# A decoder layer on eight cores: another order of the projections, and the attention pipeline shifted by a slot

## The edit

The projections are made in the order V first half, Q first half, V second half, Q second half, K. The second V half is now the one whose first products wait bank by bank (`v_rest`). VectorE and ScalarE empty the first two V banks ahead of the context codes, and the first Q half is rotated between the V halves. The x tiles lie in other memory, so the loads of chunks 3 and 4 wait for nothing; chunk 3 is loaded ahead of the first context tiles, and chunks 5 to 8 ahead of the last two. In the attention all lags grow by one slot (`NORM_LAG` by two), so that pairs of scores fall on odd slots; the turned output tiles of the first five groups go to a score bank and no longer to a key bank, and two waits move with them. There are 47 slots in place of 45, the first six of the eight output pieces stand one slot later and the last two by two.

```diff
-PROJ = [(kind, h, i) for kind in "vqk" for h in range(2) for i in range(2)]
+PROJ = [(kind, h, i) for kind, h in (("v", 0), ("q", 0), ("v", 1), ("q", 1), ("k", 0), ("k", 1)) for i in range(2)]
 K0 = 8
...
 QUARTERS = 4
-SCORE_LAG, TURN_LAG, AV_LAG = 6, 8, 9
-SUM_LAG, NORM_LAG = 13, 14
-HIGH_SLOT = ((O0 + 1, 8), (O0 + 2, 16), (O0 + 3, 24), (NATT, 32), (NATT + 1, 37))
-OUT_SLOT = [17, 21, 25, 29, 33, 37, 40, 44]
+SCORE_LAG, TURN_LAG, AV_LAG = 7, 9, 10
+SUM_LAG, NORM_LAG = 14, 16
+HIGH_SLOT = ((O0 + 1, 8), (O0 + 2, 16), (O0 + 3, 24), (NATT, 34), (NATT + 1, 39))
+OUT_SLOT = [18, 22, 26, 30, 34, 38, 42, 46]
 TWO_BANKS = 26
...
 UNITS = [(0, 0), (0, 1), (1, 0), (1, 1), (0, 2), (0, 3), (1, 2), (1, 3)]
-UNITS += [(c, t) for c in range(2, NCH) if not K0 <= c < O0 for t in range(KC if c < 4 else 1)]
+UNITS += [(c, t) for c in range(2, NCH) if not K0 <= c < O0 for t in range(KC if c in (4, 5) else 1)]
...
-    base_raw, base_lo, at_base = [], [], []
+    base_raw, base_lo = [], []
     for i in range(BASE_RAW):
...
         base_lo.append(mem.over(at, f"base_lo{i}", [P, SLOT], F32R))
-        at_base.append(at)
-    xtile = [mem.over(at_base[(4, 4, 3, 3)[t]] + 4 * D * (t % 2), f"xtile{t}", [P, D], F32) for t in range(KC)]
     w_hi, _ = mem.new("w_hi", [P, NW, SLOT], F32R)
...
     NPROB = 3
-    prob, _ = mem.new("prob", [P, NPROB, SEQ], F32)
+    prob, at_prob = mem.new("prob", [P, NPROB, SEQ], F32)
+    xtile = [mem.over(at_v1 + 4 * D * t if t < 3 else at_prob, f"xtile{t}", [P, D], F32) for t in range(KC)]
+    assert 4 * D * 3 <= 2 * KC * HH * 3 * HD and 4 * D <= 4 * NPROB * SEQ
     a_raw = mem.over(at_pT, "a_raw", [P, NK, R3], F32)
...
-        return g % 2 if g < NG - 3 else 1
+        return S_BANK[0] if g < NG - 3 else 1
...
                         sp.wait_ge(av_done, NH)
-                elif c in (3, 4):
-                    sp.wait_ge(x_turned, 2 * KC)
                 src = chunk_source(c)
...
             sp.dma_start(scal[:, 0:4], quant_in.partition_broadcast(P)).then_inc(quant_loaded, 16)
+            load_chunk(3)
             for i in range(NCR):
                 load_context(i)
-            load_chunk(3)
             load_chunk(4)
...
                 load_context(i)
-            load_chunk(5)
-            load_chunk(6)
+            for c in range(5, 9):
+                load_chunk(c)
             for i in range(2 * NCR, NK):
                 load_context(i)
-            for c in range(7, NATT):
+            for c in range(9, NATT):
                 load_chunk(c)
...
                         pe.wait_ge(k_lo, g - 1)
-                    wait(pe, a_lo_made, g - HG + 1)
                 hi, lo = (w.rearrange("p (k c) -> p k c", k=NK)
...
                 wait(pe, exp_done, pair[0])
+                if at_slot(pair[0], HG + 6) is not None:
+                    pe.wait_ge(a_lo_made, min((pair[0] - HG - 6) // HG + 1, NG - 3))
                 pe.wait_ge(k_lo, g + 1)
...
                     pe.wait_ge(k_lo, NG - 1)
-                    pe.wait_ge(a_lo_made, NG - 3)
                 for c in range(KC):
...
                 pe.wait_ge(o_normed, g + 1)
-                pe.wait_ge(k_lo, min(g + 3, NG))
-                wait(pe, a_lo_made, g if g > NG - 3 else 0)
+                if g < NG - 3:
+                    pe.wait_ge(exp_done, HG * (g + 2) + 1)
+                elif g == NG - 3:
+                    pe.wait_ge(k_lo, NG)
+                else:
+                    pe.wait_ge(a_lo_made, g)
                 pe.transpose(bank[a_bank(g)][:, 0:P], attn[:, g * P:(g + 1) * P], ident).then_inc(a_turned, 1)
...
                         turn_x(2 + c)
-            for c in range(2, 4):
-                if c == 3:
+            for c in range(2, K0):
+                weights_hi(c)
+                if PROJ[c][0] == "q":
+                    project(c, 0)
+                    continue
+                for t in range(KC):
+                    if c == 4:
+                        pe.wait_ge(v_rest, t + 1)
+                    project(c, t, (0, 1) if c == 4 else (0, 1, 2))
+                for t in range(KC if c == 4 else 0):
+                    project(c, t, (2,))
+                if c == 4:
+                    turn_rope(0)
                     turn_angles()
-                weights_hi(c)
-                for t in range(KC):
-                    if c == 2:
-                        pe.wait_ge(v_rest, t + 1)
-                    project(c, t, (0, 1) if c == 2 else (0, 1, 2))
-                for t in range(KC if c == 2 else 0):
-                    project(c, t, (2,))
-            for c in range(4, K0):
-                weights_hi(c)
-                project(c, 0)
-            turn_rope(0)
...
                     project_keys(i // QUARTERS, i % QUARTERS)
-                if i == 2:
+                if i == 3:
                     turn_rope(1)
-                if at_slot(i, NORM_LAG) is not None:
-                    turn_attn(at_slot(i, NORM_LAG))
                 if scored(i):
...
                     attend(i - AV_LAG)
+                if at_slot(i, NORM_LAG) is not None:
+                    turn_attn(at_slot(i, NORM_LAG))
                 if i in (NH + 6, NH + 7):
...
             split_high(3)
+            for v in range(2):
+                value_first(v)
             act.wait_ge(scal_made, 1)
...
                 context_affine(i)
-            for v in range(KC):
+            for v in range(2, KC):
                 value_first(v)
             split_high(4)
+            split_high(5)
             for i in range(NCR, 2 * NCR):
                 context_affine(i)
-            split_high(5)
             split_high(6)
+            split_high(7)
+            split_high(8)
+            rope_high(0)
+            for i in range(2):
+                act.wait_ge(angles_turned, i + 1)
+                nc.scalar.activation(rope_k[:, i, :], bank[5 + i][:, :], ACT.Copy).then_inc(rope_k_made, 1)
+            split_high(9)
             for v in range(KC, 2 * KC):
...
                 context_affine(i)
-            for i in range(2):
-                act.wait_ge(angles_turned, i + 1)
-                nc.scalar.activation(rope_k[:, i, :], bank[5 + i][:, :], ACT.Copy).then_inc(rope_k_made, 1)
-            split_high(7)
-            split_high(8)
-            split_high(9)
-            split_high(10)
-            rope_high(0)
-            split_high(11)
-            split_high(12)
+            for c in range(10, 13):
+                split_high(c)
             rope_high(1)
             for i in range(NSLOT):
-                if at_slot(i, NORM_LAG) is not None:
-                    attn_high(at_slot(i, NORM_LAG))
                 if 0 <= i - TURN_LAG < NH:
...
                     keys_high(at_slot(i, QUARTERS))
+                if at_slot(i, NORM_LAG) is not None:
+                    attn_high(at_slot(i, NORM_LAG))
                 for c, first in HIGH_SLOT:
...
                         split_quarter(c, i - first)
-                if i == NH + 8:
+                if i == NH + 9:
                     nc.scalar.activation(warm[:, 0:1], warm[:, 1:2], ACT.Sqrt)
...
                 split_low(c)
-            for v in range(2 * KC):
-                value_third(v)
             for h in range(2):
+                for v in range(KC * h, KC * (h + 1)):
+                    value_third(v)
                 rope_sum(h)
...
                 dve.wait_ge(used, project_count("q", h, 0))
-                if h == 0:
-                    dve.wait_ge(v3_made, 2 * KC)
+                dve.wait_ge(v3_made, KC * (h + 1))
                 src = bank[Q_BANK[h]][:, :].rearrange("p (h d) -> p h d", d=HD)
...
                 wait(dve, v3_made, v - 3)
+                if v == KC:
+                    dve.wait_ge(rope_turned, 1)
                 nc.vector.tensor_tensor(rest, bank[t][:, :].rearrange("p (h d) -> p h d", d=HD), vp[h][:, t, :, 0:HD],
...
                 group = at_slot(i, SUM_LAG)
-                if at_slot(i, NORM_LAG) is not None:
-                    attn_low(at_slot(i, NORM_LAG))
+                if at_slot(i, NORM_LAG + 1) is not None:
+                    attn_low(at_slot(i, NORM_LAG + 1))
                 if at_slot(i, QUARTERS) is not None:
...
                     attn_sums(group)
+                for n in scored(i):
+                    maximum(n)
                 if at_slot(i, QUARTERS + 1) is not None:
                     keys_low(at_slot(i, QUARTERS + 1))
-                for n in scored(i):
-                    maximum(n)
                 if 0 <= i - TURN_LAG < NH:
...
             nc.vector.reciprocal(R2, S2).then_inc(scal_made, 1)
-            for c in range(1, 4):
-                split_low(c)
+            split_low(2)
+            split_low(3)
+            for v in range(2):
+                value_parts(v)
             dve.wait_ge(tab_loaded, 16)
...
                 context_codes(i)
-            for v in range(KC):
+            for v in range(2, KC):
                 value_parts(v)
             split_low(4)
+            rope_products(0)
```

(22 more changed lines are left out.)

## What the kernel has to compute

```python
def attn(h):                      # h = layernorm(x)
    q, k, v = h @ Wq.T, h @ Wk.T, h @ Wv.T          # split into heads
    q, k = q * cos + rotate_half(q) * sin, k * cos + rotate_half(k) * sin
    attn = softmax(einsum('bhqd,bhkd->bhqk', q, k) / sqrt(32))
    return merge_heads(attn @ v) @ Wo.T
x = x + attn(layernorm(x))
x = x + matmul(fake_quant(layernorm(x), s1, z1), fake_quant(ctx, s2, z2))   # codes 0..255
# ffn: gate, up and down each with a rank-16 term
x = x + ffn(layernorm(x))         # down(silu(gate(h)) * up(h))
```

## Baseline

| | before |
|---|---|
| time, median of 2 runs | 352.41 us (350.8 to 354.01) |
| the profiled execution's own time | 351.07 us |
| span of its slowest core | 349.3 us (eight cores: 341.9 to 349.3) |
| TensorE busy | 317.5 us (91%) |
| VectorE busy | 247.8 us (71%) |
| ScalarE busy | 186.1 us (53%) |
| GpSimd busy | 49.6 us (14%) |
| mean granted TensorE clock of the slowest core | 0.872 |
| bytes loaded | 60.46 MB, 175 GB/s over the span |

### One profiled run, no edit

One profiled execution on the slowest core, in us unless ns is written; L12 is line 12 of the kernel. 1 busy time (PEld: TensorE's weight loads), 2 busy tenths in 40 slices (PEclk: granted clock), 3 DMA queues, 4 the chain that ended last, 5 costly groups with the idle time before them and its releaser, 6 DMA issues.

```text
span 349.3 us, 4595 instructions; the slowest of 8 cores (341.9 to 349.3 us)
## 1 busy us (share of the span) xinstructions
PE 317.5 (91%) x1755; PEld 254.7 (73%) x1755; DVE 247.8 (71%) x339; ACT 186.1 (53%) x253; POOL 49.6 (14%) x27
## 2 busy tenths in 40 slices
PE   7699969999688999999989787878899999999996
PEld 7688748888465777778756555557788888888983
DVE  3774699458756675674637746898999899997811
ACT  1536765146612563563254567456768787776500
POOL 0460043140221016015103400000000000000000
PEclk9698868888756888888879989999999999999995
DMA  6993478419700202000930399991599999980001
GB/s 170 300 336 96 149 203 306 154 47 299 257 0 23 98 2 101 21 1 2 238 95 0 122 308 342 318 398 53 182 326 344 296 384 304 361 319 0 2 0 60
DMA packets 16661, 61.28 MB, mean 175 GB/s; under 512 B 1440, under 2 KB 6240, under 8 KB 12544
## 3 DMA queue, kind: packets, MB, share of 16 engines
q1 hardware_dynamic: 16640, 60.99, 53.0%
HBM read 60.46 MB, written 0.52 MB: 175 GB/s over the span
## 4 chain that ended last, share of the span: by engine, by line
PE 64%; DVE 17%; DMA 8%; issue 4%; ACT 3%; POOL 2%; SPq 1%; DVEq 0%; ACTq 0%; POOLq 0%
PE bank L496 27%; PE bank L814 10%; PE bank L536 10%; DMA base_raw<-watt 6%; PE bank L579 4%; PE bank L567 4%; DVE ext_lo L1108 3%; DVE base_lo L1108 3%; PE bank L619 3%; PE bank L596 2%; DMA xtile<-x 2%; PE bank L514 2%; POOL rope L1067 1%; DVE pT_lo L1214 1%; ACT w_hi L845 1%
## 5 line engine op out<-in xcount | busy, mean ns | idle before, releaser
L1108 DVE TENSOR_TENSOR base_lo<-base_raw,w_hi 128x2048 fp32r<-128x2048 f32 (+1 forms) x23 | 52.6, 2295 | 8.0 <-ACT w_hi L845 7.5
L845 ACT ACTIVATE w_hi<-base_raw 128x2048 fp32r<-128x2048 f32 (+1 forms) x23 | 44.2, 1921 | 18.7 <-DMA base_raw<-watt 12.8
L1108 DVE TENSOR_TENSOR ext_lo<-ext_raw,w_hi 128x2048 fp32r<-128x2048 f32 (+2 forms) x21 | 47.1, 2246 | 5.7 <-ACT w_hi L845 5.5
L845 ACT ACTIVATE w_hi<-ext_raw 128x2048 fp32r<-128x2048 f32 (+2 forms) x19 | 35.7, 1878 | 6.7 <-PE bank L765 3.7
L909 ACT ACTIVATE pT_hi<-bank 128x512 f16<-128x512 f32 x32 | 19.1, 596 | 32.7 <-PE bank L579 32.4
L1214 DVE SCALAR_TENSOR_TENSOR pT_lo<-bank,pT_hi 128x512 f16<-128x512 f32 x32 | 22.1, 690 | 19.9 <-ACT pT_hi L909 19.6
L496 PE MATMUL bank<-w_hi,xT_hi 128*128 128x512 f32 x80 | 26.0, 454 | 4.2 <-DVE rope L1195 4.2
L1062 POOL TENSOR_TENSOR base_lo<-base_raw,w_hi 128x2048 fp32r<-128x2048 f32 x5 | 22.9, 4586 | 26.6 <-DVE w_hi L1284 13.4
L1209 DVE TENSOR_REDUCE neg_max<-bank 128x1 f32<-128x512 f32 x32 | 20.6, 686 | 7.4 <-PE bank L567 7.4
L496 PE MATMUL bank<-w_hi,xT_lo 128*128 128x512 f32 x80 | 24.8, 439 | 0.0
L579 PE MATMUL bank<-tab_sb,prob 128*128 128x128 f32 x128 | 22.4, 303 | 2.6 <-DVE pT_lo L1214 2.6
(11 more groups left out here) (177 smaller groups left out, 609.9 us busy)
## 6 DMA issues: line engine op xcount, KB each, us to landing
base_raw<-watt SPq DMA_DIRECT2D x12, 1024.0 KB, 9.4
ext_raw<-wgu SPq DMA_DIRECT2D x12, 1024.0 KB, 11.1
base_raw<-wgu SPq DMA_DIRECT2D x8, 1024.0 KB, 12.1
ext_raw<-wdown SPq DMA_DIRECT2D x7, 1040.0 KB, 11.6
base_raw<-wdown SPq DMA_DIRECT2D x4, 1040.0 KB, 10.9
c_raw<-ctx SPq DMA_DIRECT2D x8, 512.0 KB, 6.1
base_raw<-watt SPq DMA_DIRECT2D x8, 512.0 KB, 6.2
gb_raw<-gu_b SPq DMA_DIRECT2D x5, 384.0 KB, 11.5
```

Of the source, the lines that this page charges most:

```text
L845: nc.scalar.activation(w_hi[:, c % NW, 0:width(c)], raw(c)[:, 0:width(c)], ACT.Copy).then_inc(w_hi_made, 1)
L1108: nc.vector.tensor_tensor(low(c)[:, 0:n], raw(c)[:, 0:n], w_hi[:, c % NW, 0:n].bitcast(F32), ALU.subtract).then_inc(low_made["V"], 1)
```

## Measured

The edit cost 0.77% of the run time.

The kernel after takes 353.19 us (median of 45 runs) where the one before takes 349.96 us (median of 42 runs): a ratio of 1.0077, 95% interval 1.0064 to 1.0090. The change makes the kernel slower by 0.8%, about 2.7 us. 344.4 us and a range from 338.5 to 350.5 us had been forecast. The run that was profiled took 351.80 us, and its longest core has a span of 350.0 us.

The account below looks back on a forecast made before the run. TensorE was taken to bound the kernel up to the attention slots, with three gaps. Gains of 10.3 us, less 1.3 us for the tail and 1 us more, gave 8 us: 352.4 - 8 = 344.4 us, range 338.5 to 350.5.

Parts of the forecast that it names:

- a longer tail: End of attention: two more slots, about 0.65 us idle in each, cost 1.3 us.
- 1 us of reserve: Whole kernel: 1 us taken off because the order leaves the weights' DMA and the granted clock untouched.
- The strongest rival: Attention: one more head left lengthens the tail by 5 us or more, late key chunk reopens gaps; about 355 us; slower: 0.04.
- The early gain: Up to the attention slots: closed TensorE gaps and faster matmuls behind them bring 10.3 us together.
- three terms: TensorE's gaps before attention: 4.2 us at second V half, 3.5 us at second rotated Q, 1.4 us at first score.
- matmuls at the better pace: Behind the early gaps: some 20 matmuls no longer run slower, about 1.2 us gained.
- The 4.2 us gap before the second half of V: TensorE waits for VectorE to empty the first V bank behind context codes; all 4.2 us expected to go.
- the second rotated Q: TensorE waits 3.9 us for GpSimd; of this and a smaller 0.6 us, 3.5 us expected back.

Follow-up runs that it names:

- The attention half alone: Old projections with the change's new attention slots, edited on the kernel before: 351.90 us against 341.49 us, ratio 1.0362.
- the projection half with the old slots: The whole change's projections with the lags, banks and 45 slots of the kernel before: 333.87 us against 341.49 us, ratio 0.9821.

## Afterwards

### Why the prediction was wrong

**The main cause.** The kernel got slower because the turned output tiles of the first five head groups now stand in the bank of the even scores, and the next score has to wait until ScalarE and VectorE have read the tile, which both do behind the rotation of a key group. TensorE waits five times for it, 7.3 us in the profiled run: four times about 1.1 us and once 2.8 us. With the tiles back in the key banks and their reads back in the old places, but the new projections, the longer lags and the 47 slots kept, the kernel took 342.58 us where the whole change took 352.03 us and the kernel before 349.36 us. With the bank left as it is and only the two reads moved ahead of the key rotation's last steps it ran at 0.994 of before (338.50 us against 341.49 us), and on cores with a granted clock above 0.93 its median span was 334.5 us where the whole change has 343.3 us. Both take the loss away, so the cause is shown and not only argued: the bank is shared, and what makes it dear is the place of the reads.

**What failed.** The sum of the forecast had two entries against the change, 1.3 us for a longer tail and 1 us of reserve, and none for the moved bank. That is the step that failed: the wait that the next score now has was put at nothing, where it measured 7.3 us, and the kernel with the bank costs 9.5 us more than the one without. The diff had the wait in plain sight: `pe.wait_ge(a_lo_made, ...)` was added to `score`, and taken out of the key projection. Before, the tile was turned two slots ahead of the key matmul that needed its bank; after, it is turned at the end of one slot and the score that needs the bank comes in the next, with only a quarter of a key group (6 matmuls of 0.26 us, about 1.6 us) between. The path turn, high part, low part takes 2.95 us (129.34 to 132.29 us) when it stands behind the keys, and 0.94 us where it doesn't, as before. 2.95 less 1.6 us gives 1.35 us, near the measured 1.15 us; as all the instructions existed in the trace before, a wait of about this size could have been worked out from it. The strongest rival, at about 355 us, named a tail that grows by 5 us or more and late key chunks that open the early gaps anew. That it comes close to the 353.19 us is luck for the most part: the tail did grow by 4.1 us with the key banks and the lower clock (32.4 against 28.3 us), yet that kernel is faster than the one before, and the gap before the second V half stayed closed.

**The last of the five waits, and the clock behind it.** It is 2.8 us long, and behind it TensorE runs at half its rate. The stretch from 195.12 to 204.20 us of the slowest core after (length, busy time of PE, PEld, DVE, ACT and POOL, granted clock, DMA share, GB/s):

```profile
195.12:204.20 9.08, 8.02 (x38) 5.93 (x40) 3.90 (x8) 3.05 (x7) 0.00 (x0) 0.50 0.99 297
```

A granted clock of 0.50 is the level of 1.2 GHz. A matmul of the output projection starts 0.43 us after the one ahead of it there and 0.23 us after it at 219 us. The Trainium skill, "TensorE: Matmul & The Clock Gate", section "What's actually happening", has the array fall to 1.2 GHz in idleness and rise to 2.4 GHz by activity; the trace agrees in direction, with 0.50 behind the 2.8 us wait. But the wait is only part of the reason. Between the last key matmul and the end of the output projection the clock stood at 0.50 for a median of 3 us per core before, of 7 us with the tiles in the key banks and of 10 us with the whole change, and on two cores of the whole change it fell before the wait began. Nor does it add much to the price: side by side this stretch took 35.6 us with the whole change and 32.4 us with the key banks, 3.2 us more, of which the wait is 2.8 us. The key slots ahead of it took 4.9 us more (104.0 against 99.1 us), of which the four short waits are about 4.5 us on the cores at the lower clock. Between 110 and 180 us, behind such a short wait, the granted clock fell to 0.50 on five cores of the eight; with the key banks it did so on none.

**The early gain was right in its place and oversized.** The new projection order alone ran at 0.982 of before, 6.1 us. In the whole change the first key matmul came 6.4 us earlier and the first score 7.7 us, where the forecast had 10.3 us. TensorE's waits from 38 us to the first score fell from 9.8 to 3.0 us (medians of the cores), by 6.8 us in place of the 9.1 us that three terms gave them; the rest, 0.9 us, is near the 1.2 us that were put on matmuls at the better pace. Two terms were too large.

- The 4.2 us gap before the second half of V was read from the slowest core. On two others it was 1.9 us, and the median of the eight is 3.1 us. It did vanish, and TensorE runs without a gap from 43.04 us to the end of V and Q at 82.42 us, but it was never worth 4.2 us on every core.
- Of the 3.9 us for the second rotated Q (and a smaller 0.6 us) 3.5 us were to come back; a wait of 3.4 us was still there, and of 2.8 and 3.1 us on two other cores, with 6.0 and 7.6 us on the two cores that had the higher clock. The forecast had GpSimd's work on V out of the way, which it is. But the rotation's products stand on VectorE behind the emptying of four V banks, the last two context codes and the low part of a key chunk. ScalarE's first reads of those V banks stood in turn behind the high part of a chunk that began at 73.91 us, after 4.6 us of waiting for its load. So VectorE came to the V banks at 78.06 us, to the low part at 87.23 us and to the products at 89.43 us, 7 us after TensorE had left the second Q half at 82.42 us. The releaser that the profile names (GpSimd) was only the last link; the step that failed is to have taken it for the cause. These are the links, on ScalarE, VectorE and TensorE:

```profile
73.91 1.92 ACT L847 ACTIVATE w_hi<-base_raw 128x2048 fp32r<-128x2048 f32 x1 [4.60 <-DMA base_raw<-watt]
75.73 2.04 ACT L894 ACTIVATE vp<-bank 128x512 bf16<-128x512 f32 x4
```

```profile
78.06 0.68 DVE L1199 TENSOR_TENSOR rope<-bank,vp 128x512 f32<-128x512 f32 x1
...
87.23 2.28 DVE L1111 TENSOR_TENSOR base_lo<-base_raw,w_hi 128x2048 fp32r<-128x2048 f32 x1
89.43 0.68 DVE L1160 TENSOR_TENSOR rope<-bank,tab_sb 128x512 f32<-128x512 f32 x1
```

```profile
92.28 1.09 PE L550 MATMUL bank<-tab_sb,rope 128*128 128x128 f32 x4 [3.38 <-POOL rope L1070]
```

**The longer tail was right in kind.** With 47 slots and the tiles in the key banks, the stretch from the last key matmul to the end of the output projection was 3.3 us longer than with 45 slots on the same occasion (32.2 against 28.9 us), where 1.3 us had been taken, and the key stretch ahead of it 1.8 us shorter (96.2 against 98.0 us). The difference of the two kernels is 2.9 us (336.73 and 333.87 us), or 1.6 us by the median span of the cores above 0.93.

**The account with the clock held.** By the median spans of the cores above 0.93, the projections bring 5.5 us, the lags cost 1.6 us, and the shared bank with its reads about 11.7 us, which makes the 7.7 us that the change costs there. Of these the bank's share joins two occasions, each measured against its own kernel before. Between 0.85 and 0.89 the bank costs 9.8 us, and the projections and lags together bring 6.6 us. The attention half alone costs 10.3 us above 0.93 (346.9 against 336.7 us), and in time it ran at 1.036 of before. That is not more than its parts in the whole change, 13.3 us, though it looks so beside the 0.8% that were measured mostly at the lower clock. There the share of the lags alone isn't known. At the higher clock the projection half with the old slots is the best of the kernels.

What stays open is why the attention half costs 3 us less on top of the old projections than on top of the new ones; its five waits are the same 9.3 us in both.

### What to carry to other kernels

A tile that is moved to another bank takes a new neighbour, and the price is read from the path turn, first read, second read against the work that the writer has left before it needs the bank again. On engines that work in order, ask what stands ahead of each of those reads: here the same bank cost no wait in four of five places once the two reads stood ahead of the last steps of the key rotation. And a gap that is read on the slowest core is a bound, not a gain: look at two more cores, and follow its releaser back one engine further than the row names.

### What the hardware showed beyond that

The loss hangs on the clock the other way round than one may think. Cores with a granted clock above 0.93 lost 7.7 us by the change, those near 0.87 only 4.0 us, since a faster TensorE reaches the same wait earlier while the other engines don't get faster: the five waits were 9.3 us on a core at 0.94 and 7.3 us on cores at 0.87 in the same run. At the first wait the six key matmuls are done in 1.6 us there in place of 1.8 us, and the way from the turn to the second read takes 3.7 us in place of 2.95 us, as VectorE's sum of the key rotation now waits for GpSimd, which made the low part of a chunk in 4.58 us ahead of its share in the rotation (4.56 us at 0.87).

The level differed from occasion to occasion, within one run and even within one die: in the profiled run two cores of a die stood at 0.94 and 0.95, the other two at 0.87 and 0.88. The kernel before took 341.5 us on one occasion and 349.4 us on another, both on the chip of the same number, so the level can't be put down to the chip alone. A comparison of times across occasions would have been worth nothing here; the spans of cores at the same level could be compared, and those of the kernel before agreed within 1.4 us from one occasion to the other.
